# A third buffer for x and an earlier split of the context in wide attention; an earlier split of z and a key projection in two sweeps in channel mix

### Which function is being tuned?

```python
# wide attention: one head of 512 features, over the context (h_lojban)
q = einsum('blh,oh->blo', x, w_q)
k = einsum('bsh,oh->bso', ctx, w_k)
v = einsum('bsh,oh->bso', ctx, w_v)
probs = softmax(einsum('blh,bsh->bls', q, k) / sqrt(512))
x = x + alpha * (einsum('bls,bsh->blh', probs, v) @ w_o.T)
...
# channel mix: z = og * g is written by time mix before it
x1 = x + z @ Wo.T
xc = _ln(x1, ln2_w, ln2_b)
sx2 = concatenate([state[:, 0:1] - xc[:, :1], xc[:, :-1] - xc[:, 1:]], axis=1)
xk2 = xc + sx2 * ffn_maa_k
xr2 = xc + sx2 * ffn_maa_r
rr = sigmoid(xr2 @ Wfr.T)
kk = square(relu(xk2 @ Wfk.T))
return x1 + rr * (kk @ Wfv.T)
```

### What was edited?

In wide attention x has three buffers with a semaphore each, and the context is loaded ahead of x in each step of the load program. The context of the next sequence is split within the turn: on ScalarE behind the high part of the transposed probabilities, on GpSimd at the head of the turn. In channel mix z of the next sequence is split within the turn too: on ScalarE behind the high part of the receptance mix, on GpSimd behind the normalization's scale. The key projection runs first all passes that read the high part of the mix, for both banks, and then all that read its low part.

```diff
--- before.py
+++ after.py
@@ -1374,7 +1374,8 @@
                                               ALU.subtract).then_inc(*folded.inc())
                 scale = float(D) ** -0.5
 
-                x = both(ctx, tile, "B_x", [P, NT, D])
+                NXB = 3
+                x = [tile(ctx, f"B_x{i}", [P, NT, D]) for i in range(NXB)]
                 cT = tile(ctx, "B_cT", [P, KC, T])
                 cTp = both(ctx, pair, "B_cTp", [P, KC, T])
                 xTp = pair(ctx, "B_xTp", [P, KC, T])
@@ -1390,7 +1391,7 @@
                 fb, sb, tb, ob = banks[0:4], banks[4], banks[5], banks[6:8]
                 TURNS = range(B + 1)
 
-                ld_x, ld_c, st = sig.two("B_ld_x"), sig.dma("B_ld_c"), sig.dma("B_st", True)
+                ld_x, ld_c, st = [sig.dma(f"B_ld_x{i}") for i in range(NXB)], sig.dma("B_ld_c"), sig.dma("B_st", True)
                 mm, qk, pt, pv = [sig(f"B_{n}") for n in ("mm", "qk", "pt", "pv")]
                 hi, hi_c, exped, pT_hi = [sig(f"B_{n}") for n in ("hi", "hi_c", "exped", "pT_hi")]
                 ev, smaxed, nmax, recip, pT_lo, out = [sig(f"B_{n}") for n in ("ev", "smaxed", "nmax", "recip", "pT_lo", "out")]
@@ -1400,23 +1401,23 @@
                     SP.wait_ge(*folded(8))
                     SP.wait_ge(*vec(1))
                     for b in range(B):
-                        if b >= 2:
-                            SP.wait_ge(*out(NT * (b - 1)))
-                        SP.dma_start(x[b % 2][:, :, :], tokens(x_in, b)).then_inc(*ld_x[b % 2].inc())
                         if b:
                             SP.wait_ge(*lo_c(b))
                         SP.dma_start(cT[:, :, :], features(d["ctxT"], b)).then_inc(*ld_c.inc())
+                        if b >= NXB:
+                            SP.wait_ge(*out(NT * (b - NXB + 1)))
+                        SP.dma_start(x[b % NXB][:, :, :], tokens(x_in, b)).then_inc(*ld_x[b % NXB].inc())
 
                 def pe_program():
                     PE.wait_ge(*folded(8))
                     for c in TURNS:
                         f, b = c, c - 1
                         if f < B:
-                            PE.wait_ge(*ld_x[f % 2](f // 2 + 1))
+                            PE.wait_ge(*ld_x[f % NXB](f // NXB + 1))
                             if f:
                                 PE.wait_ge(*ev(6 * f))
                             for i in range(2):
-                                xpose(x[f % 2], fb[i], i).then_inc(*mm.inc())
+                                xpose(x[f % NXB], fb[i], i).then_inc(*mm.inc())
                         if b >= 0:
                             PE.wait_ge(*ev(6 * b + 4))
                             if b:
@@ -1458,14 +1459,17 @@
                         ACTE.wait_ge(*mm(6 * f + n + 1))
                         ACTE.activation(dst, bank, ACT.Copy).then_inc(*hi.inc())
 
+                    def split_c(f):
+                        ACTE.wait_ge(*ld_c(f + 1))
+                        if f >= 2:
+                            ACTE.wait_ge(*qk(f - 1))
+                            ACTE.wait_ge(*mm(6 * (f - 1)))
+                        ACTE.activation(cTp[f % 2][0][:, :, :], cT[:, :, :], ACT.Copy).then_inc(*hi_c.inc())
+
+                    split_c(0)
                     for c in TURNS:
                         f, b = c, c - 1
                         if f < B:
-                            ACTE.wait_ge(*ld_c(f + 1))
-                            if f >= 2:
-                                ACTE.wait_ge(*qk(f - 1))
-                                ACTE.wait_ge(*mm(6 * (f - 1)))
-                            ACTE.activation(cTp[f % 2][0][:, :, :], cT[:, :, :], ACT.Copy).then_inc(*hi_c.inc())
                             if f:
                                 ACTE.wait_ge(*mm(6 * (f - 1) + 4))
                             for i in range(2):
@@ -1486,6 +1490,8 @@
                             if b:
                                 ACTE.wait_ge(*pv(NT * b))
                             ACTE.activation(pTp[0][:, :, :], as2(tb), ACT.Copy).then_inc(*pT_hi.inc())
+                        if f + 1 < B:
+                            split_c(f + 1)
                         if f < B:
                             if f >= 2:
                                 ACTE.wait_ge(*pv(NT * (f - 1)))
@@ -1531,17 +1537,21 @@
                             DVE.wait_ge(*recip(2 * b + 2))
                             for t in range(NT):
                                 DVE.wait_ge(*pv(NT * b + t + 1))
-                                DVE.scalar_tensor_tensor(y[:, t, :], ob[t][:, :], rsum[:, t:t + 1], x[b % 2][:, t, :],
+                                DVE.scalar_tensor_tensor(y[:, t, :], ob[t][:, :], rsum[:, t:t + 1], x[b % NXB][:, t, :],
                                                          ALU.mult, ALU.add).then_inc(*out.inc())
 
                 def pool_program():
                     POOL.wait_ge(*folded(8))
+                    def split_c(f):
+                        POOL.wait_ge(*hi_c(f + 1))
+                        POOL.tensor_tensor(cTp[f % 2][1][:, :, :], cT[:, :, :], cTp[f % 2][0][:, :, :].bitcast(F32),
+                                           ALU.subtract).then_inc(*lo_c.inc())
+
+                    split_c(0)
                     for c in TURNS:
                         f, b = c, c - 1
-                        if f < B:
-                            POOL.wait_ge(*hi_c(f + 1))
-                            POOL.tensor_tensor(cTp[f % 2][1][:, :, :], cT[:, :, :], cTp[f % 2][0][:, :, :].bitcast(F32),
-                                               ALU.subtract).then_inc(*lo_c.inc())
+                        if f + 1 < B:
+                            split_c(f + 1)
                         if b >= 0:
                             POOL.wait_ge(*out(NT * (b + 1)))
                             POOL.dma_start(tokens(x_out, b), y[:, :, :]).then_inc(*st.inc())
@@ -1611,6 +1621,21 @@
 
                 def pe_program():
                     PE.wait_ge(*wlo(4))
+                    def passes_T(bank, w, xT, c2, with_lo):
+
+                        for c in range(2):
+                            m = 2 * c2 + c
+                            for k in range(KC):
+                                cols = slice(m * P, (m + 1) * P)
+                                if with_lo:
+                                    ins = PE.matmul(bank[:, c * T:(c + 1) * T], w[0][:, k, cols], xT[1][:, k, :],
+                                                    start=False, stop=c == 1 and k == KC - 1)
+                                else:
+                                    for part in range(2):
+                                        ins = PE.matmul(bank[:, c * T:(c + 1) * T], w[part][:, k, cols], xT[0][:, k, :],
+                                                        start=c == 0 and k == 0 and part == 0, stop=False)
+                        return ins
+
                     for c in TURNS:
                         f, m, v = c, c - 1, c - 2
                         if f < B:
@@ -1626,11 +1651,14 @@
                                     PE.wait_ge(*gated(NT * (v - 1) + t + 1))
                                 proj_N(banks[6 + t], wfv, kkp[v % 2], t).then_inc(*mmv.inc())
                         if 0 <= m < B:
-                            PE.wait_ge(*lo_mk(m + 1))
+                            PE.wait_ge(*hi_mk(m + 1))
                             for c2 in range(2):
                                 if m:
                                     PE.wait_ge(*tanh(2 * (m - 1) + c2 + 1))
-                                proj_T(banks[4 + c2], wfk, mkp, c2).then_inc(*mmk.inc())
+                                passes_T(banks[4 + c2], wfk, mkp, c2, False)
+                            PE.wait_ge(*lo_mk(m + 1))
+                            for c2 in range(2):
+                                passes_T(banks[4 + c2], wfk, mkp, c2, True).then_inc(*mmk.inc())
                             PE.wait_ge(*lo_mr(m + 1))
                             for t in range(NT):
                                 PE.wait_ge(*relu(2 * m + t + 1))
@@ -1645,13 +1673,15 @@
                 def act_program():
                     ACTE.wait_ge(*wlo(4))
                     ACTE.wait_ge(*vec(4))
+                    def split_z(b):
+                        ACTE.wait_ge(*ld_z(b + 1))
+                        if b:
+                            ACTE.wait_ge(*mmo(NT * b))
+                        ACTE.activation(zTp[0][:, :, :], zT[:, :, :], ACT.Copy).then_inc(*hi_z.inc())
+
+                    split_z(0)
                     for c in TURNS:
                         f, m = c, c - 1
-                        if f < B:
-                            ACTE.wait_ge(*ld_z(f + 1))
-                            if f:
-                                ACTE.wait_ge(*mmo(NT * f))
-                            ACTE.activation(zTp[0][:, :, :], zT[:, :, :], ACT.Copy).then_inc(*hi_z.inc())
                         if 0 <= m < B:
                             ACTE.wait_ge(*mixk(m + 1))
                             if m:
@@ -1661,6 +1691,9 @@
```

(11 more changed lines are left out.)

### What does the profiler show before the change?

How to read it: one execution, slowest core, us unless ns; L and a number is a source line. 1 busy time by engine, 2 the same in 40 slices (tenths; PEclk the granted TensorE clock), 3 DMA queues, 4 the chain that set the end, 5 groups by cost and what they waited for, 6 DMA issues and landing times. The chain is left out here.

```text
span 4784.4 us, 68948 instructions
## 1 busy us (share of the span) xinstructions
PE 4022.5 (84%) x24992; PEld 3265.9 (68%) x24992; DVE 2554.3 (53%) x5804; ACT 1772.0 (37%) x4451; POOL 2492.5 (52%) x2090
## 2 busy tenths in 40 slices
PE   5989986787589998989985688858988884999999
PEld 4777775776466666666663576747777763999998
DVE  4666764222267777787875444436666663122121
ACT  3666663222112222222222222226666663333332
POOL 2766763111168888888886344416676761111110
PEclk8999998888788999898986788879999996999999
DMA  4454442112244445454443211134444432000000
GB/s 120 112 125 120 116 121 84 54 57 66 74 108 122 135 117 135 124 131 119 139 111 114 72 53 49 45 98 107 111 112 114 118 94 95 27 19 27 18 27 18
DMA packets 312930, 431.54 MB, mean 90 GB/s; under 512 B 69808, under 2 KB 217776, under 8 KB 312592
## 3 DMA queue, kind: packets, MB, share of 16 engines
q1 hardware_dynamic: 305680, 401.96, 31.7%
q0 software_dynamic: 6912, 25.17, 1.3%
HBM read 267.64 MB, written 58.72 MB: 68 GB/s over the span
## 5 line engine op out<-in xcount | busy, mean ns | idle before, releaser
L1292 POOL TENSOR_TENSOR C_V<-C_S,C_rT 128x1024 f32<-128x1024 f32 x256 | 552.4, 2158 | 125.5 <-DVE C_S L1228 125.3
L657 POOL TENSOR_SCALAR E_s<-E_s,E_rsum 128x256 f32<-128x256 f32 x512 | 471.8, 938 | 225.1 <-DVE E_rsum L631 225.1
L657 POOL TENSOR_SCALAR A_s<-A_s,A_rsum 128x256 f32<-128x256 f32 x512 | 467.9, 931 | 232.0 <-DVE A_rsum L631 230.3
L1888 DVE TENSOR_TENSOR F_hp_lo<-F_h,F_hp_hi 128x512 fp32r<-128x512 f32 x128 | 88.6, 692 | 496.5 <-ACT F_hp_hi L1863 496.3
L1228 DVE TENSOR_TENSOR_SCAN C_S<-bank,C_K 128x512 f32<-128x512 f32 x256 | 310.9, 1214 | 47.7 <-POOL C_K L1302 38.4
L455 ACT ACTIVATE A_s<-A_s,A_smin 128x256 f32<-128x256 f32 x512 | 256.1, 501 | 208.6 <-DVE A_smin L545 198.4
L455 ACT ACTIVATE E_s<-E_s,E_smin 128x256 f32<-128x256 f32 x512 | 256.1, 501 | 206.4 <-DVE E_smin L545 197.1
L1217 DVE TENSOR_TENSOR C_V<-C_V,vbank 128x1024 f32<-128x1024 f32 x256 | 308.0, 1203 | 18.8 <-DMA C_V<-act_vT 18.6
L1302 POOL TENSOR_TENSOR C_K<-C_V 128x508 f32<-128x508 f32 x256 | 273.6, 1069 | 55.3 <-DVE C_V L1217 55.2
L954 PE MATMUL bank<-C_V,C_gather 128*32 128x256 f32 x2048 | 187.1, 430 | 87.7 <-DVE C_yT L1236 64.2
L545 DVE CUSTOM_DVE_ANT_0 E_s<-vbank,E_mb 128x256 f32<-128x256 f32 x512 | 194.4, 416 | 65.8 <-PE vbank L350 65.7
(11 more groups left out here) (390 smaller groups left out, 12620.4 us busy)
## 6 DMA issues: line engine op xcount, KB each, us to landing
C_V<-act_vT SPq DMA_DIRECT2D x256, 512.0 KB
A_Qs<-A_QKp_hi SPq DMA_DIRECT2D x128, 128.0 KB, 2.5
A_Ks<-A_QKp_hi SPq DMA_DIRECT2D x128, 128.0 KB, 2.5
E_Ks<-E_QKp_hi SPq DMA_DIRECT2D x128, 128.0 KB, 2.5
E_Qs<-E_QKp_hi SPq DMA_DIRECT2D x128, 128.0 KB, 2.5
A_raw<-in_ctx SPq DMA_DIRECT2D x16, 512.0 KB, 4.1
A_whole<-in_xT SPq DMA_DIRECT2D x16, 512.0 KB, 5.1
A_Qs<-A_QKp_lo SPq DMA_DIRECT2D x64, 128.0 KB, 2.5
```

What stands on the lines that cost most here:

```text
L657: POOL.tensor_scalar(sm[h % NS][:, t, :], sm[h % NS][:, t, :], rsum_t[:, t, h:h + 1], None, ALU.mult).then_inc(*normed.inc())
L1292: POOL.tensor_tensor(Vk[N % NV][:, :, :].rearrange("p j (t e) -> p j t e", e=2), Sx[N % NX][:, :, :, None].broadcast_to([P, JQ, TP, 2]), r ...
L1888: DVE.tensor_tensor(hp[n % NH][1][:, :, :], hf[n % 2][:, :, :], hp[n % NH][0][:, :, :].bitcast(F32), ALU.subtract).then_inc(*lo_h.inc())
```

### How fast was the old version?

| what | value |
|---|---|
| measured time, median of 3 | 4799.01 us (4795.38 to 4803.19) |
| the profiled execution, its own time | 4786.11 us |
| span of its trace | 4784.4 us |
| TensorE busy | 4022.5 us (84%) |
| VectorE busy | 2554.3 us (53%) |
| GpSimd busy | 2492.5 us (52%) |
| ScalarE busy | 1772.0 us (37%) |
| wide attention, 829 to 1255 us: TensorE busy | 330.50 of 426.00 us, granted clock 0.88 |
| channel mix, 2650 to 3153 us: TensorE busy | 410.88 of 503.00 us, granted clock 0.88 |

### Did it help?

Change in run time: -4.7%.

The changed kernel takes 4566.57 us (median of 4, 4561.95 to 4573.21); the kernel before, in all its runs beside it, 4797.19 us (median of 4, 4773.38 to 4803.19). The ratio is 0.9529, with a 95% interval of 0.9504 to 0.9554: 230.6 us less between the medians. The profiled execution of the changed kernel took 4573.21 us.

What follows compares the result with a forecast made beforehand. TensorE was taken to bound both stages, stopping once a turn. 86.4 + 76.0 + 39 + 36 = 237 us off 4799 gives 4562; with 8 us left for new waits, 4570 us, 8 times in 10 between 4545 and 4625.

Steps and rivals of the forecast that it cites:

- Both waits leave the path: TensorE's waits for the x load in wide attention (86.4 us) and low half of z in channel mix (76.0 us) go.
- The half clock goes with the pause: Slow TensorE stretches behind the pauses return 2.6 us a turn in wide attention (39 us), 2.4 in channel mix (36 us).
- How many turns recur: Wide attention: 15 waits and 15 half-clock stretches counted; channel mix: 16 waits less the 41.1 us start, fifteen stretches.
- The 8 us kept for new waits: Both stages: 8 us left for new short waits, from earlier exponentials and softmax transposes, and VectorE's chain in channel mix.
- The two sweeps buy little and cost some tenths: Channel mix key projection: same 48 products, little gain; receptance projection may lose some tenths waiting for the first evicted bank.
- The way to the other side: Waits move to mix operands and softmax, half clock stays, late bank adds 0.7 us in 16 turns: 4810 us; slower 0.02.

### Why was the prediction right, and the step in it that was mis-sized?

**The measured time and the forecast.** 4570 us was forecast and 4566.57 us measured, against 4797.19 us before; the direction, the two causes and the size were right. The main cause: TensorE no longer pauses once a turn for x and for z. It had waited 80.5 us in 14 turns of wide attention and 76.0 us in 15 turns of channel mix, and behind each pause it ran for a few us at half clock: in one turn of wide attention 5.3 us at a granted 0.50, in one of channel mix about 5.2 us, with 0.50 over the first 4.8. Now it is busy for 260.00 of 260.00 us and 300.00 of 300.00 us inside the two stages, at a clock of 1.00, and they take 115.5 and 112.2 us less.

**Both waits leave the path: right.** With only the third buffer for x added to the kernel before, wide attention fell from 467.9 to 352.3 us and the kernel took 4680.58 us; with only that buffer taken from the changed kernel, the stage was back at 464.8 us. With only the split of z moved a turn ahead, channel mix fell from 533.2 to 421.9 us and the kernel took 4684.41 us. The buffer and the z split are the whole gain as the stage lengths have it: alone they take 115.6 and 111.3 us off their stages, together they took 227.7. By the medians the two alone add up to 217 us, 13 less than the 230.6; single runs of the kernel before lie up to 36 us apart (4773.38 to 4809.72). The earlier context split and load added nothing in steady state, and the two sweeps neither.

**The half clock goes with the pause: right, and it is about a third of the gain.** The prediction counted 75 us for it, which no wait shows: 2.6 us a turn in wide attention, 2.4 us in channel mix. TensorE's busy time over the span fell from 4022.5 to 3957.4 us for the same 24992 matmuls. Throwaway products in the pauses of the old kernel, with z no earlier, gave 31.3 us in channel mix, where the prediction had 36, and the products ran at 0.40 us instead of 0.63. The Trainium skill, TensorE: Matmul & The Clock Gate, section "HAM oscillation — how this bites in real kernels", describes a kernel in which a DMA wait between groups of matmuls sends the array back to half rate in every iteration, and advises a loop that does not pause between them. The traces here agree: over the first 4.8 us behind each recurring pause the granted clock was 0.50 to 0.70 in wide attention and 0.50 to 0.57 in channel mix, and it is 1.00 where the pause is gone.

**How many turns recur: mis-sized.** For channel mix the wait at the start of the stage (41.1 us) was taken off the sum. For wide attention it was not: all 86.4 us in 15 waits were counted as saved, with 15 stretches of half clock. The first of those waits is for the first load, and it is still there (6.7 us). The sum should have read 80.5 + 76.0 + 14 x 2.6 + 15 x 2.4 = 229 us, and not 237. The medians differ by 230.6 us, and the two stages by 227.7 us. The 2.6 us were also read from one turn in which the slow stretch was long: only 7 of the 14 turns had 0.50 for the whole of the first 4.8 us. A turn of 26.3 us less its wait of 5.75 us is 2.4 us longer than the 18.17 us it takes now, so 2.4 is the average, 3 us less over the stage.

**The 8 us kept for new waits: not needed.** Wide attention has no wait at all in steady state, and its turn of 18.17 us is TensorE's own work (17.5 was forecast). In channel mix the turn is 23.15 us (23.5 was forecast). The allowance of 8 us and the 8 us counted too many cancel by luck, so the forecast lies nearer to the time than its terms deserved.

**The two sweeps buy little and cost some tenths: right.** These are the key projection's passes over the high half first and over the low half after. Without them, in steady state, the low half of the key mix is ready 2.35 us before the key projection starts. With them the turn is 0.15 us longer, some 2 us in all, where the first key bank is evicted later, and the start of the stage gives about as much back.

**The way to the other side did not come.** The prediction's rival was that the waits only move, to the mix operands or the softmax, and keep the clock low. That would have shown as new recurring waits; none of the kind is in the trace. The throwaway products did show such a move in the old wide attention (1.72 us on the split of x, where ScalarE splits the context, loaded behind x, before it evicts x). These waits came to 21.8 us in 14 turns and ate most of the 36 us expected there: that stage gained 3.6 us. With the third buffer the wait does not recur, whether the context is loaded behind x or ahead of it.

### What carries over to other kernels?

Price a wait of TensorE as the wait and the half-clock stretch behind it: here on average 5.75 + 2.4 us and 5.1 + 2.4 us a turn, so the second term was over four tenths of the first. Read it from several turns, as one turn can have a long stretch. Take waits at a stage's start out before multiplying by turns, for every stage alike. When one wait on a turn's head goes, ask which load or split comes just behind it: in wide attention, giving back the clock alone uncovered a wait of 1.72 us, while a buffer that moved the load a turn ahead did not.

### What did the runs show of the hardware that was not expected?

A short wait can bring the half clock too. With TensorE's pauses in the old kernel filled with throwaway products, two waits remained at the head of a wide attention turn, about 3 us of products apart: 0.8 to 1.4 us for x, then 1.5 to 1.8 us (once 0.4) for the split parts of x. In 11 of 14 turns the clock was 1.00 over the 5 us behind the second. In the other three it was 0.66 over 5 us: in the turn that began at 904.34 us, products that had taken 0.28 us took 0.42 from 910.41 us on, for about 3 us. The wait just before was 1.72 us there, and a wait of 1.72 us in another turn was followed by 1.00, so its length alone does not decide; what does is not shown.

VectorE and GpSimd seem to hold each other up, and moving the z split moved the place. VectorE's normalization of x (timelines of VectorE before, then VectorE and GpSimd after):

```profile
2866.90 2.54 DVE L230 TENSOR_SCALAR D_xn<-D_x,D_agg,D_rstd 128x512 f32<-128x512 f32 x2
```

```profile
2737.13 4.44 DVE L230 TENSOR_SCALAR D_xn<-D_x,D_agg,D_rstd 128x512 f32<-128x512 f32 x2
...
2736.76 2.71 POOL L1769 TENSOR_TENSOR D_zTp_lo<-D_zT,D_zTp_hi 128x1024 fp32r<-128x1024 f32 x1
```

The two instructions take 4.44 us beside GpSimd's z split and the copy of 1.05 us behind it; before, beside the copy alone, they took 2.54 us. One takes 0.53 us at best. GpSimd's z split itself takes 2.71 us in the middle now and 2.43 before. In return the key mix, beside which that split ran before, fell from 0.965 to 0.481 us an instruction. The Trainium skill, SBUF — State Buffer, section "Who interferes with whom", has it that these two engines share one pair of ports as an exclusive lock. The longer times where the two overlap agree with that. Neither is on the path, as TensorE never waits for them in steady state. That the overlap is the cause was not tested by a run of its own.
